# A decoder's self attention: loop body of two steps for eight, transposed rows kept whole in SBUF, values' product beside the projection

## The chip, the cores and the metric

One core of one Trainium2 chip runs the kernel. The metric is the device time of one execution in microseconds; lower is better.

## The reference

The reference is a decoder of six sublayers on x of shape (64, 128, 128) in float32, each followed by a layer norm. Only the first one is touched here:

```python
x = _layernorm(x + _L0_attn_ref(x, L0_attn_q_weight, L0_attn_v_weight, L0_attn_out_w, L0_attn_out_b), axis=-1)
...
def _L0_attn_ref(x, q_weight, v_weight, out_w, out_b):   # x: (tbm); 16 heads of 8
    scale = 1.0 / math.sqrt(head_dim)
    q = jnp.einsum('tbm,mhd->tbhd', x, q_weight)
    k = jnp.einsum('tbm,mhd->tbhd', x, q_weight)
    squared_dist = qq[:, None] + kk[None, :] - 2.0 * qk
    attn_weights = jax.nn.softmax(-squared_dist * scale, axis=1)
    A = jnp.einsum('mhd,nhd->hmn', q_weight, q_weight) * scale
    PXA = jnp.einsum('tsbh,sbhm->tbhm', attn_weights, jnp.einsum('tbm,hmn->tbhn', x, A))
    PXAV = jnp.einsum('tbhm,mhd->tbhd', PXA, v_weight).reshape(x.shape[0], x.shape[1], -1)
    return PXAV @ out_w.T + out_b
```

The attention runs over axis 0, so each of the 128 positions of axis 1 is a problem of its own with 64 tokens. The other five sublayers (cross attention, a mixture of experts between gated layers, linear attention, a second cross attention, and a block on selected tokens) follow.

## The kernel before

build runs one stage after another, each in a block of its own with its own semaphores: phase_a (self attention), phase_b (cross attention), phase_c, phase_d, phase_e, phase_f, with norm_rows in between. In a block each engine has its own instruction stream, written by hand, and the streams wait for each other by semaphores: done(eng, sem, n) waits until the n-th piece of work is counted.

phase_a takes two positions in a step (j = 0 and 1), N = 64 steps. Steps (line 63) makes the loop of each engine: a straight head from step -ahead to first, a hardware loop (Fori) whose body holds `unroll` steps, and a straight tail. The stage before has Steps(N, 2, 4, 8, unroll=8) (line 160): a head of steps -2 to 7, six passes of eight steps (8 to 55), a tail. In the loop n is a register, s a constant.

In step n TensorE issues, in this order (lines 351 to 363):

- scores(n), L320: 32 small matmuls into the four banks of ps_s,
- turn_back(n - 3), L340: a transpose of o,
- project(n + 2), L306: four matmuls, xT against the projections, into ps_q,
- attend(n - 1), L332: 16 matmuls of the exponentials against the block-diagonal values vbd, into av,
- values(n + 1), L311: one matmul that has xT as its stationary side and val as its moving side, into ps_v,
- output(n - 3), L347: four matmuls.

A float32 matmul shows as two records of load and matmul in the profile, a transpose as one.

ScalarE, in step n: values (L270, ps_v into vbd, two copies of 64x128), back (L277), exps (L263), features (L256, L257: lin and sqr from ps_q). VectorE: normalize (L391, L394), residual (L400, adds ps_out onto xa), operands (L385, L387: ka and qa), spread (L404, statistics). GpSimd adds the output's bias to xa (L244), which waits for no other engine but for the arrival of x.

SP's queue: xT lies in SBUF as a ring of two chunks of four steps. SP issues chunk 0 (L211), x of the first eight steps (L214), chunk 1, the rest of x (L216, 3.5 MB). Each further chunk waits until values has used up the one before the last (L219). Behind chunk 2 it issues the weights of later stages (L223), then, between the chunks, the stores of finished rows to the DRAM tensor sums (L202, after r_sb) and their way back into X in the layout of the other stages (L207, after the stores' landing). TensorE waits for a chunk in project (L303).

Other places that the prediction speaks of: phase_b's loop holds four steps (line 449, unroll=4); its scores (L571) read b_mb at an address from a register. phase_d's loop holds two steps (line 1146).

Of the kernel before, what the change touches and what calls it, by code (L numbers as in the profile page):

```python
# [18 lines left out]
ACT = mybir.ActivationFunctionType  # L19
AX = mybir.AxisListType  # L20

B, S, D = 64, 128, 128
SC = 77
H, HD = 16, 8
# [31 lines left out]
def done(eng, sem, n, per=1):  # L56

    if isinstance(n, int) and n < 0:
        return
    eng.wait_ge(sem, n * per + per)  # L60
# [92 lines left out]
def phase_a(nc, st, dram, later):  # L153
# [3 lines left out]
    N = S // 2  # L157
    CH = 4
    C = N // CH
    plan = Steps(N, 2, 4, 8, unroll=8)  # L160
    FIRST = 8
    with ExitStack() as ctx:
        f = Frame(nc, ctx, "a")
        xT = f.sb("xT", [D, 2 * CH, 128])
        xa = f.sb("xa", [128, N, D])
# [23 lines left out]
            "back_in", "later_in", "vec", "var_sb", "std_sb", "m_sb", "m_ps", "mean_sb")  # L189
        x_in = f.sems("x_in0", "x_in1")  # L190
        block = f.block()
# [4 lines left out]
        @block.sync  # L196
        def _(sp):
            def store(part):
                sp.wait_ge(r_sb, part.stop)
                for j in range(2):  # L200
                    dst = sums[2 * part.start + j:2 * part.stop:2].rearrange("n t d -> t n d")
                    sp.dma_start(dst, xa[64 * j:64 * j + 64, part, :]).then_inc(stored, 16)  # L202

            def bring(i, part):
                sp.wait_ge(stored, 32 * (i + 1))
                rows = slice(2 * part.start, 2 * part.stop)
                sp.dma_start(st.X[rows], sums[rows]).then_inc(back_in, 16)  # L207

            def chunk(c):
                at = CH * (c % 2)  # L210
                sp.dma_start(xT[:, at:at + CH, :], dram["xT"][:, CH * c:CH * c + CH, :]).then_inc(x_in[c % 2], 16)  # L211

            chunk(0)
            sp.dma_start(xa[:, 0:FIRST, :], dram["x"][:, 0:FIRST, :]).then_inc(first_in, 16)  # L214
            chunk(1)
            sp.dma_start(xa[:, FIRST:N, :], dram["x"][:, FIRST:N, :]).then_inc(landed, 16)  # L216
            parts = [slice(8 * i, 8 * i + 8) for i in range(N // 8 - 1)] + [slice(N - 8, N - 4), slice(N - 4, N)]
            for c in range(2, C):
                sp.wait_ge(v_ps, CH * (c - 1))  # L219
                chunk(c)  # L220
                if c == 2:
                    for dst, src in later:
                        sp.dma_start(dst, src).then_inc(later_in, 16)  # L223
                if c >= 4 and c % 2 == 0:
                    store(parts[(c - 4) // 2])
                if c >= 5 and c % 2 == 1:
                    bring((c - 5) // 2, parts[(c - 5) // 2])
            for i in range((C - 4) // 2, len(parts)):
                store(parts[i])
                bring(i, parts[i])  # L230
            sp.wait_ge(back_in, 16 * len(parts))
            sp.wait_ge(later_in, 16 * len(later))

        @block.gpsimd
        def _(pool):
            nc.gpsimd.memset(mbd[:], 0.0).then_inc(cst, 1)
            nc.gpsimd.tensor_tensor(half[:], st.ident[:, 0:T], st.ident[:, T:2 * T], ALU.add).then_inc(cst, 1)
            pool.wait_ge(first_in, 16)

            def step(n, s):  # L240
                if isinstance(n, int) and n == FIRST - 1:
                    pool.wait_ge(landed, 16)
                if plan.has(n):
                    nc.gpsimd.tensor_tensor(xa[:, n, :], xa[:, n, :], st.w["a_outb"][:], ALU.add).then_inc(xb_sb, 1)  # L244
            plan.run(pool, step)

        @block.scalar
        def _(act):
            act.wait_ge(cst, 4)
            act.wait_ge(wv_ps, 2)  # L250
# [13 lines left out]

            def values(n, s):
                done(act, v_ps, n)
                done(act, av_ps, n - 2)
                for j in range(2):
                    rows = slice(64 * j, 64 * j + 64)
                    last = nc.scalar.activation(vbd[rows, s, :, j, 0:8], ps_v[rows, 0:128].rearrange("p (h d) -> p h d", d=HD),  # L270
                                                ACT.Copy)
                last.then_inc(v_sb, 1)

            def back(n, s):
# [3 lines left out]

            def step(n, s):
                if plan.has(n):  # L280
                    values(n, s % 2)
                if plan.has(n - 3):
                    back(n - 3, (s + 1) % 2)
                if plan.has(n):
                    exps(n, s % 2)
                if plan.has(n + 2):
                    features(n + 2, s % 2)
            plan.run(act, step)
# [4 lines left out]
        def _(pe):  # L293
# [4 lines left out]
            pe.wait_ge(wv_sb, 2)  # L298
            pe.wait_ge(cst, 4)

            def project(n, s):
                if s % CH == 0:
                    pe.wait_ge(x_in[s // CH], 2 * n + (16 - 8 * (s // CH)))  # L303
                done(pe, f_sb, n - 1)
                for g in range(G):
                    last = nc.tensor.matmul(ps_q[:, 128 * g:128 * g + 128], st.w["a_wq3"][:, g, :], xT[:, s, :], start=True, stop=True)  # L306
                last.then_inc(q_ps, 1)

            def values(n, s):
                done(pe, v_sb, n - 1)  # L310
                nc.tensor.matmul(ps_v[:, 0:128], xT[:, s, :], val[:], start=True, stop=True).then_inc(v_ps, 1)  # L311

# [38 lines left out]
            def step(n, s):  # L351
                if plan.has(n):
                    scores(n, s % 2)
                if plan.has(n - 3):
                    turn_back(n - 3, (s + 1) % 2)
                if plan.has(n + 2):
                    project(n + 2, (s + 2) % 8)
                if plan.has(n - 1):
                    attend(n - 1, (s + 1) % 2)
                if plan.has(n + 1):  # L360
                    values(n + 1, (s + 1) % 8)
                if plan.has(n - 3):
                    output(n - 3, (s + 1) % 2)
            plan.run(pe, step)
# [6 lines left out]
        def _(dve):  # L371
# [10 lines left out]
            def operands(n, s):  # L382
# [4 lines left out]
                nc.vector.tensor_tensor(qa[:, s].rearrange("p g t -> p (g t)"), lin[:, s], sqr[:, s], ALU.min).then_inc(k_sb, 1)  # L387

            def normalize(n, s):
                done(dve, av_ps, n)  # L390
# [15 lines left out]
            def step(n, s):  # L406
                if plan.has(n - 2):
                    normalize(n - 2, s % 2)
                if plan.has(n - 4):
                    residual(n - 4, s % 2)  # L410
                if plan.has(n + 1):
                    operands(n + 1, (s + 1) % 2)
                if plan.has(n - 4):
                    spread(n - 4, s % 2)
            plan.run(dve, step)
# [2062 lines left out]
```

## Time and profile before

| | us |
|---|---|
| median of 3 runs | 2343.16 |
| lowest and highest of them | 2318.5, 2344.09 |
| the profiled execution, its own time | 2310.75 |
| its span | 2308.9 |
| outside the span | 1.85 |
| TensorE busy in the span | 2041.5 |
| VectorE, ScalarE, GpSimd busy | 1396.2, 1131.4, 778.0 |

The span runs from the first to the last instruction of the profiled execution; all times of rows count from its start. PE is TensorE's matmuls, PEld its weight loads (beside the matmuls), DVE is VectorE, ACT is ScalarE, POOL is GpSimd, SPq is the queue of SyncE. The granted clock is given as a share of full speed: 1.00 is 2.4 GHz, 0.50 is 1.2 GHz. "issue" as a releaser is time in which an engine waited for nothing that the profile shows.

### The profile page before, as it was taken

The page shows a single profiled execution, that of the slowest core. Times are in us where ns is not written, and L with a number is a line of the kernel's source. Part 1 is how long each engine was busy: PE and PEld are TensorE (multiplying, and loading weights), DVE is VectorE, ACT ScalarE, POOL GpSimd, SP SyncE. Part 2 cuts the span into 40 slices and gives each one's busy share as a digit, 9 for nine tenths or more (in the row PEclk, how much of TensorE's full clock was granted, in tenths as well). Part 3 has the DMA queues.
Part 4 walks back from the last instruction along what each step waited for, and adds up shares of the span by engine and source line. Part 5 has one row for each costly group of instructions (what it writes and reads, how often), then busy time and mean ns, then how long its engine had stood idle before and what let it go on. Part 6 is the DMA issues. An engine that isn't in the chain of part 4 may idle for free. (4 is left out here: it accounts for less than half of the span.)

```text
span 2308.9 us, 51980 instructions
## 1 busy us (share of the span) xinstructions
PE 2041.5 (88%) x18311; PEld 1448.8 (63%) x18311; DVE 1396.2 (60%) x2715; ACT 1131.4 (49%) x2183; POOL 778.0 (34%) x680
## 2 busy tenths in 40 slices
PE   7879995999997999999997999999999999963763
PEld 6768783766665444444443775448988988952542
DVE  4544346999994454455543993336666666666665
ACT  5655554888884333333333662334555555551223
POOL 5000004666662333333333440004444444433020
PEclk9998676999998999999999998999999999985766
DMA  6221122000000411111110004753223223220002
GB/s 210 45 45 35 39 39 68 9 7 8 7 4 31 161 47 64 73 73 73 61 50 37 1 0 182 306 233 95 79 80 90 79 80 90 79 65 19 1 1 73
DMA packets 126560, 158.22 MB, mean 69 GB/s; under 512 B 6796, under 2 KB 112268, under 8 KB 116748
## 3 DMA queue, kind: packets, MB, share of 16 engines
q1 hardware_dynamic: 125852, 155.74, 20.9%
q8 instruction: 99, 1.62, 0.3%
q10 hardware_dynamic: 576, 0.59, 0.1%
q14 instruction: 33, 0.27, 0.0%
HBM read 107.26 MB, written 49.05 MB: 68 GB/s over the span
## 5 line engine op out<-in xcount | busy, mean ns | idle before, releaser
L1461 POOL TENSOR_TENSOR e_pn<-e_p,e_rc 128x1232 f32<-128x1232 f32 x64 | 219.2, 3424 | 229.8 <-DVE e_rc L1689 229.8
L831 POOL TENSOR_TENSOR c_gu<-c_tb,c_sg 128x512 f32<-128x512 f32 x128 | 161.9, 1265 | 331.6 <-PE c_ps_y L876 166.2
L965 ACT ACTIVATE c_sg<-c_ps_a 128x512 f32<-128x512 f32 x160 | 95.5, 597 | 239.3 <-PE c_ps_b L861 239.1
L1614 ACT ACTIVATE EW<-e_ps 128x512 f32<-128x512 f32 (+1 forms) x192 | 99.9, 523 | 167.2 <-PE e_ps L1535 167.2
L1546 PE MATMUL e_ps<-e_vo,EW 128*128 128x128 f32 x1280 | 173.8, 275 | 2.8 <-DVE X L1694 1.8
L652 ACT ACTIVATE b_pT<-b_ps_t 77x512 f32<-77x512 f32 x256 | 144.8, 590 | 58.9 <-PE b_ps_t L584 54.2
L1686 DVE TENSOR_REDUCE e_rs<-e_p 128x16 f32<-128x1232 f32 x64 | 91.9, 1436 | 134.1 <-ACT e_p L1607 134.1
L1515 PE MATMUL e_ps<-cT,e_g 128*128 (+1 forms) x1024 | 166.8, 296 | 5.2 <-ACT EW L1601 5.2
L860 PE MATMUL c_ps_a<-c_h,w_c_w 128*128 128x512 f32 x320 | 167.0, 604 | 0.0
L861 PE MATMUL c_ps_b<-c_h,w_c_w 128*128 128x512 f32 x320 | 164.3, 595 | 0.0
L876 PE MATMUL c_ps_y<-c_gu,w_c_w 128*128 128x512 f32 x320 | 163.3, 592 | 0.5 <-POOL c_gu L831 0.5
L1546 PEld LDWEIGHTS e_ps<-e_vo,EW 128*128 128x128 f32 x1280 | 158.9, 192 | 3.6 <-issue 3.6
L1502 PE MATMUL e_ps<-EW,e_xT 128*128 128x308 f32 x512 | 149.5, 433 | 8.2 <-ACT EW L1601 8.2
L584 PE MATMUL b_ps_t<-identity,b_p 128*77 128x128 f32 x1024 | 149.0, 279 | 0.8 <-ACT b_pT L652 0.7
L524 POOL TENSOR_TENSOR b_p<-b_p,b_rc 128x1232 f32<-128x1232 f32 x64 | 143.9, 2249 | 10.0 <-DVE b_rc L695 9.3
L1515 PEld LDWEIGHTS e_ps<-cT,e_g 128*128 128x128 f32 x1024 | 141.9, 191 | 8.0 <-ACT EW L1601 7.9
L1039 DVE TENSOR_TENSOR c_tb<-c_ps_b,c_cb 128x512 f32<-128x512 f32 x128 | 88.0, 688 | 95.5 <-PE c_ps_b L861 95.4
L1601 ACT ACTIVATE EW<-e_ps 128x462 f32<-128x462 f32 (+1 forms) x192 | 98.5, 513 | 86.6 <-PE e_ps L1515 86.6
L1492 PE MATMUL e_ps<-e_wvo,cT 128*128 128x512 f32 (+1 forms) x312 | 136.8, 601 | 0.9 <-DVE e_g L1655 0.9
L584 PEld LDWEIGHTS b_ps_t<-identity,b_p 128*77 128x77 f32 x1024 | 119.1, 150 | 28.9 <-issue 26.2
L1502 PEld LDWEIGHTS e_ps<-EW,e_xT 128*128 128x128 f32 x512 | 92.2, 190 | 43.3 <-ACT EW L1601 8.3
L861 PEld LDWEIGHTS c_ps_b<-c_h,w_c_w 128*128 128x128 f32 x320 | 61.1, 191 | 77.2 <-issue 77.2
(381 smaller groups left out, 4386.1 us busy)
## 6 DMA issues: line engine op xcount, KB each, us to landing
e_vo<-vo_dram SPq DMA_DIRECT2D x64, 640.0 KB, 4.5
vo_dram<-e_vb SPq DMA_DIRECT2D x38, 1024.0 KB, 3.8
c_cb<-cb_dram SPq DMA_DIRECT2D x32, 1024.0 KB, 5.6
a_xT<-xT_dram SPq DMA_DIRECT2D x16, 256.0 KB, 3.8
out_dram<-X SPq DMA_DIRECT2D x8, 512.0 KB, 4.5
a_xa<-x_dram SPq DMA_DIRECT2D x1, 3584.0 KB, 13.1
sums_dram<-a_xa SPq DMA_DIRECT2D x14, 256.0 KB, 3.7
X<-sums_dram SPq DMA_DIRECT2D x7, 512.0 KB
```

The costliest lines, as they stand in the source:

```text
L524: nc.gpsimd.tensor_tensor(p[:, s], p[:, s], rc[:, s % 2].unsqueeze(2).to_broadcast([S, H, SC]), ALU.mult).then_inc(pn_sb, 1)
L584: last = nc.tensor.transpose(ps_t[:, j % 2, S * g:S * g + S], p[:, s, 4 * g + j, :], st.ident[:])
L652: nc.scalar.activation(pT[0:SC, s % 2, j].rearrange("p g q -> p (g q)"), ps_t[:, j % 2, :], ACT.Copy).then_inc(t_sb, 1)
L831: nc.gpsimd.tensor_tensor(gu[:, i % GR, :], tb[:, i % 2, :], sg[:, q, :], ALU.mult).then_inc(gp_sb, 1)
L860: nc.tensor.matmul(ps_a[:, bank, :], w1, rhs, start=True, stop=True)
L861: nc.tensor.matmul(ps_b[:, bank, :], w2, rhs, start=True, stop=True).then_inc(sem, 1)
L876: nc.tensor.matmul(ps_y[:, s, :], st.w["c_w2"][:, SEQ[i], :], gu[:, i % GR, :], start=i == 0, stop=i == U - 1).then_inc(y_ps, 1)
L1461: nc.gpsimd.tensor_tensor(pn[:, s % 2, 0:SC, :], p[:, s % 2].rearrange("p h k -> p k h"), rc[:, s % 2].unsqueeze(1).to_broadcast([S, SC, H ...
L1492: nc.tensor.matmul(ps[0:rows(m), 4 * (m % 2) + j, :], st.cT[:, VC * m:VC * m + rows(m)], wvo[:, 512 * j:512 * j + 512], start=True, stop=T ...
L1502: last = nc.tensor.matmul(ps_s[:, i, 0:4 * SC], xT[:, s, :], kk[:, s // 2, 4 * i:4 * i + 4, s % 2, :], start=True, stop=True)
L1515: last = nc.tensor.matmul(ps_k[:, (h - a) * 2 * SC:(h - a + 1) * 2 * SC], g[:, 8 * (s % 2) + h, :], pair, start=True, stop=True)
L1546: last = nc.tensor.matmul(ps_y[:, 0:D], pT[:, s % 2, j, :], vo[:, s, j, :], start=j == 0, stop=j == PC - 1)
```

## The change

The stage's plan becomes Steps(N, 2, 4, 6): a head of steps -2 to 5, 28 passes of two steps (6 to 61), a tail. xT holds all 64 steps in SBUF; SP issues x and xT in three parts each, then the weights of later stages, and after that only stores and their way back. project reads xT at an address from a register. A matmul's stationary side stays at a fixed address: GpSimd copies the step's columns of xT into a ring of two, xv (columns, counted by xv_sb), and values reads that. TensorE's values moves ahead of attend, beside the projection. The copies of ps_v into vbd move from ScalarE to VectorE, behind normalize. TensorE waits for both first parts before it starts, and for all of x and xT ahead of step 5's projection; ScalarE's wait for cst goes.

```diff
--- before.py
+++ after.py
@@ -155,13 +155,12 @@
 
     G, R, T = 4, 4, B
     N = S // 2
-    CH = 4
-    C = N // CH
-    plan = Steps(N, 2, 4, 8, unroll=8)
+    plan = Steps(N, 2, 4, 6)
     FIRST = 8
     with ExitStack() as ctx:
         f = Frame(nc, ctx, "a")
-        xT = f.sb("xT", [D, 2 * CH, 128])
+        xT = f.sb("xT", [D, N, 128])
+        xv = f.sb("xv", [D, 2, 128])
         xa = f.sb("xa", [128, N, D])
         lin = f.sb("lin", [128, 2, G * 128])
         sqr = f.sb("sqr", [128, 2, G * 128])
@@ -187,7 +186,7 @@
             "cst", "wv_ps", "wv_sb", "first_in", "landed", "q_ps", "f_sb", "k_sb", "v_ps", "v_sb", "s_ps",
             "p_sb", "av_ps", "rec_sb", "o_sb", "oT_ps", "oT_sb", "out_ps", "xb_sb", "r_sb", "st_sb", "stored",
             "back_in", "later_in", "vec", "var_sb", "std_sb", "m_sb", "m_ps", "mean_sb")
-        x_in = f.sems("x_in0", "x_in1")
+        (xv_sb,) = f.sems("xv_sb")
         block = f.block()
         sums = dram["sums"]
         feat = st.w["a_feat"]
@@ -206,28 +205,15 @@
                 rows = slice(2 * part.start, 2 * part.stop)
                 sp.dma_start(st.X[rows], sums[rows]).then_inc(back_in, 16)
 
-            def chunk(c):
-                at = CH * (c % 2)
-                sp.dma_start(xT[:, at:at + CH, :], dram["xT"][:, CH * c:CH * c + CH, :]).then_inc(x_in[c % 2], 16)
-
-            chunk(0)
-            sp.dma_start(xa[:, 0:FIRST, :], dram["x"][:, 0:FIRST, :]).then_inc(first_in, 16)
-            chunk(1)
-            sp.dma_start(xa[:, FIRST:N, :], dram["x"][:, FIRST:N, :]).then_inc(landed, 16)
+            for part, sem in ((slice(0, FIRST), first_in), (slice(FIRST, N // 2), landed), (slice(N // 2, N), landed)):
+                sp.dma_start(xT[:, part, :], dram["xT"][:, part, :]).then_inc(sem, 16)
+                sp.dma_start(xa[:, part, :], dram["x"][:, part, :]).then_inc(sem, 16)
+            for dst, src in later:
+                sp.dma_start(dst, src).then_inc(later_in, 16)
             parts = [slice(8 * i, 8 * i + 8) for i in range(N // 8 - 1)] + [slice(N - 8, N - 4), slice(N - 4, N)]
-            for c in range(2, C):
-                sp.wait_ge(v_ps, CH * (c - 1))
-                chunk(c)
-                if c == 2:
-                    for dst, src in later:
-                        sp.dma_start(dst, src).then_inc(later_in, 16)
-                if c >= 4 and c % 2 == 0:
-                    store(parts[(c - 4) // 2])
-                if c >= 5 and c % 2 == 1:
-                    bring((c - 5) // 2, parts[(c - 5) // 2])
-            for i in range((C - 4) // 2, len(parts)):
-                store(parts[i])
-                bring(i, parts[i])
+            for i, part in enumerate(parts):
+                store(part)
+                bring(i, part)
             sp.wait_ge(back_in, 16 * len(parts))
             sp.wait_ge(later_in, 16 * len(later))
 
@@ -235,18 +221,23 @@
         def _(pool):
             nc.gpsimd.memset(mbd[:], 0.0).then_inc(cst, 1)
             nc.gpsimd.tensor_tensor(half[:], st.ident[:, 0:T], st.ident[:, T:2 * T], ALU.add).then_inc(cst, 1)
-            pool.wait_ge(first_in, 16)
+            pool.wait_ge(first_in, 32)
+
+            def columns(n, s):
+                done(pool, v_ps, n - 2)
+                nc.gpsimd.tensor_copy(xv[:, s, :], xT[:, n, :]).then_inc(xv_sb, 1)
 
             def step(n, s):
-                if isinstance(n, int) and n == FIRST - 1:
-                    pool.wait_ge(landed, 16)
+                if isinstance(n, int) and n == plan.first - 1:
+                    pool.wait_ge(landed, 64)
+                if plan.has(n + 2):
+                    columns(n + 2, s)
                 if plan.has(n):
                     nc.gpsimd.tensor_tensor(xa[:, n, :], xa[:, n, :], st.w["a_outb"][:], ALU.add).then_inc(xb_sb, 1)
             plan.run(pool, step)
 
         @block.scalar
         def _(act):
-            act.wait_ge(cst, 4)
             act.wait_ge(wv_ps, 2)
             nc.scalar.activation(val[:], ps_out[:, 0:128], ACT.Copy, scale=0.5 * c2).then_inc(wv_sb, 1)
 
@@ -262,29 +253,18 @@
                 done(act, av_ps, n - 2)
                 nc.scalar.activation(p[:, s], ps_s[:, :, 0:256], ACT.Exp, scale=c2).then_inc(p_sb, 1)
 
-            def values(n, s):
-                done(act, v_ps, n)
-                done(act, av_ps, n - 2)
-                for j in range(2):
-                    rows = slice(64 * j, 64 * j + 64)
-                    last = nc.scalar.activation(vbd[rows, s, :, j, 0:8], ps_v[rows, 0:128].rearrange("p (h d) -> p h d", d=HD),
-                                                ACT.Copy)
-                last.then_inc(v_sb, 1)
-
             def back(n, s):
                 done(act, oT_ps, n)
                 done(act, out_ps, n - 2)
                 nc.scalar.activation(oT[:, s, :], ps_oT, ACT.Copy).then_inc(oT_sb, 1)
 
             def step(n, s):
-                if plan.has(n):
-                    values(n, s % 2)
                 if plan.has(n - 3):
-                    back(n - 3, (s + 1) % 2)
-                if plan.has(n):
-                    exps(n, s % 2)
+                    back(n - 3, 1 - s)
+                if plan.has(n):
+                    exps(n, s)
                 if plan.has(n + 2):
-                    features(n + 2, s % 2)
+                    features(n + 2, s)
             plan.run(act, step)
             act.wait_ge(var_sb, 1)
             nc.scalar.activation(mstd[:], mv[:], ACT.Sqrt).then_inc(std_sb, 1)
@@ -297,18 +277,18 @@
             nc.tensor.matmul(ps_out[:, 0:128], st.w["a_wqT"][:], cbd[:], start=True, stop=True).then_inc(wv_ps, 1)
             pe.wait_ge(wv_sb, 2)
             pe.wait_ge(cst, 4)
-
-            def project(n, s):
-                if s % CH == 0:
-                    pe.wait_ge(x_in[s // CH], 2 * n + (16 - 8 * (s // CH)))
+            pe.wait_ge(first_in, 32)
+
+            def project(n):
                 done(pe, f_sb, n - 1)
                 for g in range(G):
-                    last = nc.tensor.matmul(ps_q[:, 128 * g:128 * g + 128], st.w["a_wq3"][:, g, :], xT[:, s, :], start=True, stop=True)
+                    last = nc.tensor.matmul(ps_q[:, 128 * g:128 * g + 128], st.w["a_wq3"][:, g, :], xT[:, n, :], start=True, stop=True)
                 last.then_inc(q_ps, 1)
 
             def values(n, s):
+                done(pe, xv_sb, n)
                 done(pe, v_sb, n - 1)
-                nc.tensor.matmul(ps_v[:, 0:128], xT[:, s, :], val[:], start=True, stop=True).then_inc(v_ps, 1)
+                nc.tensor.matmul(ps_v[:, 0:128], xv[:, s, :], val[:], start=True, stop=True).then_inc(v_ps, 1)
 
             def scores(n, s):
                 done(pe, k_sb, n)
@@ -350,17 +330,19 @@
 
             def step(n, s):
                 if plan.has(n):
-                    scores(n, s % 2)
+                    scores(n, s)
                 if plan.has(n - 3):
-                    turn_back(n - 3, (s + 1) % 2)
+                    turn_back(n - 3, 1 - s)
+                if isinstance(n, int) and n == plan.first - 1:
+                    pe.wait_ge(landed, 64)
                 if plan.has(n + 2):
-                    project(n + 2, (s + 2) % 8)
+                    project(n + 2)
+                if plan.has(n + 1):
+                    values(n + 1, 1 - s)
                 if plan.has(n - 1):
-                    attend(n - 1, (s + 1) % 2)
-                if plan.has(n + 1):
-                    values(n + 1, (s + 1) % 8)
+                    attend(n - 1, 1 - s)
                 if plan.has(n - 3):
-                    output(n - 3, (s + 1) % 2)
+                    output(n - 3, 1 - s)
             plan.run(pe, step)
             pe.wait_ge(m_sb, 4)
             for i in range(2):
@@ -386,6 +368,15 @@
                                                in1=sqr[:, s], op0=ALU.mult, op1=ALU.min)
                 nc.vector.tensor_tensor(qa[:, s].rearrange("p g t -> p (g t)"), lin[:, s], sqr[:, s], ALU.min).then_inc(k_sb, 1)
 
+            def values(n, s):
+                done(dve, v_ps, n)
+                done(dve, av_ps, n - 2)
+                for j in range(2):
+                    rows = slice(64 * j, 64 * j + 64)
+                    last = nc.vector.tensor_copy(vbd[rows, s, :, j, 0:8],
+                                                 ps_v[rows, 0:128].rearrange("p (h d) -> p h d", d=HD))
+                last.then_inc(v_sb, 1)
+
             def normalize(n, s):
                 done(dve, av_ps, n)
                 nc.vector.reciprocal(rec[:], av[:, :, :, 8]).then_inc(rec_sb, 1)
@@ -405,13 +396,15 @@
 
             def step(n, s):
                 if plan.has(n - 2):
-                    normalize(n - 2, s % 2)
+                    normalize(n - 2, s)
+                if plan.has(n):
+                    values(n, s)
                 if plan.has(n - 4):
-                    residual(n - 4, s % 2)
+                    residual(n - 4, s)
                 if plan.has(n + 1):
-                    operands(n + 1, (s + 1) % 2)
+                    operands(n + 1, 1 - s)
                 if plan.has(n - 4):
-                    spread(n - 4, s % 2)
+                    spread(n - 4, s)
             plan.run(dve, step)
             done(dve, st_sb, N - 1)
             me, cve = st.STATS[:, :, 1], st.STATS[:, :, 2]
```

## Rows read from the trace of the kernel before

**Rows 1.** The page, parts 1 and 2: engines, and TensorE's clock in 40 slices

```profile
PE 2041.5 (88%) x18311; PEld 1448.8 (63%) x18311; DVE 1396.2 (60%) x2715; ACT 1131.4 (49%) x2183; POOL 778.0 (34%) x680
...
PEclk9998676999998999999999998999999999985766
```

**Rows 2.** Sums by stretch: busy us (instructions), granted clock, DMA share, GB/s

```profile
54.01:86.41 32.40, 32.40 (x922) 28.29 (x920) 18.55 (x48) 23.84 (x49) 0.00 (x0) 1.00 0.26 54
92.61:98.02 5.41, 5.41 (x116) 4.75 (x116) 0.55 (x2) 3.13 (x6) 0.00 (x0) 0.68 0.02 6
172.55:184.21 11.66, 11.66 (x231) 10.16 (x231) 2.87 (x8) 6.12 (x12) 0.00 (x0) 0.62 0.02 4
254.96:303.57 48.61, 48.61 (x805) 42.05 (x805) 14.46 (x38) 22.42 (x42) 0.00 (x0) 0.50 0.08 19
54.01:335.22 281.21, 251.62 (x6098) 219.15 (x6096) 122.79 (x318) 160.94 (x319) 0.00 (x0) 0.82 0.21 41
439.62:460.65 21.03, 19.93 (x256) 14.61 (x257) 19.47 (x24) 17.12 (x35) 14.25 (x16) 1.00 0.03 7
```

**Rows 3.** Waits, 54.01 to 335.22 us: us in total, times, longest

```profile
PE a_ps_s L320 <- issue: 29.6, 6, 6.5
```

**Rows 4.** Timeline of TensorE: start us, us, instruction, [idle before it <-releaser]

```profile
36.76 0.33 PE L320 MATMUL a_ps_s<-a_qa,a_ka 32*64 32x64 f32 x4 [0.96 <-issue]
...
44.64 0.65 PE L306 MATMUL a_ps_q<-a_xT,w_a_wq 128*128 128x128 f32 x3 [2.69 <-issue]
...
85.79 0.66 PE L347 MATMUL a_ps_out<-w_a_outw,a_oT 128*64 128x128 f32 x8
92.61 0.70 PE L320 MATMUL a_ps_s<-a_qa,a_ka 32*64 32x64 f32 x27 [6.16 <-issue]
```

**Rows 5.** DMA queues, 54 to 336 us: packets, MB, share

```profile
q8 instruction: 57, 0.93, 1.6%
```

**Rows 6.** DMA queues, 500 to 660 us: the only queue listed

```profile
q1 hardware_dynamic: 2160, 1.18, 3.1%
```

**Rows 7.** Timeline, second stage and fourth stage

```profile
449.35 0.29 POOL L531 COPY b_vpad<-CTX 77x128 f32 x1
...
449.99 0.38 PEld L571 LDWEIGHTS b_ps_s<-b_mb,b_identb 128*128 128x128 bf16 x4 [0.21 <-issue]
449.99 0.70 PE L571 MATMUL b_ps_s<-b_mb,b_identb 128*128 x4
...
1294.79 0.42 DVE L1311 TENSOR_TENSOR d_v<-d_ps_p,w_d_bqkv 128x256 f32<-128x256 f32 x1 [0.28 <-issue]
```

**Rows 8.** Groups of GpSimd by form, 7 to 51 us: count, busy us, mean ns

```profile
L244 POOL TENSOR_TENSOR a_xa<-a_xa,w_a_outb 128x128 f32 x48 | 24.4, 546 | 0.0
```

**Rows 9.** Groups of all engines by form, 54.01 to 86.41 us

```profile
L385 DVE SCALAR_TENSOR_TENSOR a_ka<-a_lin,w_a_feat,a_sqr 128x512 f32<-128x512 f32 x8 | 6.0, 751 | 0.0
...
L387 DVE TENSOR_TENSOR a_qa<-a_lin,a_sqr 128x512 f32<-128x512 f32 x8 | 5.5, 683 | 0.0
...
L394 DVE TENSOR_TENSOR a_o<-a_ps_av,a_rec 128x128 f32<-128x128 f32 x8 | 2.3, 291 | 0.5
```

**Rows 10.** Groups of VectorE by form, 22 to 49 us

```profile
L387 DVE TENSOR_TENSOR a_qa<-a_lin,a_sqr 128x512 f32<-128x512 f32 x6 | 5.4, 898 | 0.0
L385 DVE SCALAR_TENSOR_TENSOR a_ka<-a_lin,w_a_feat,a_sqr 128x512 f32<-128x512 f32 x5 | 4.5, 909 | 0.0
```

**Rows 11.** Timeline of the start, and DMA issues of 7 to 27 us

```profile
7.50 0.43 SPq L214 DMA_DIRECT2D a_xa<-x_dram  x1
...
8.45 0.43 SPq L216 DMA_DIRECT2D a_xa<-x_dram  x1
...
10.81 2.08 PE L306 MATMUL a_ps_q<-a_xT,w_a_wq 128*128 128x128 f32 x8 [1.71 <-ACT a_val L251]
...
a_xa<-x_dram SPq DMA_DIRECT2D x1, 3584.0 KB, 13.1
...
a_xa<-x_dram SPq DMA_DIRECT2D x1, 512.0 KB, 3.9
```

More of the change, by code:

```diff
@@ L279, in step @@
             def step(n, s):
+                if plan.has(n - 3):
+                    back(n - 3, 1 - s)
                 if plan.has(n):
-                    values(n, s % 2)
-                if plan.has(n - 3):
-                    back(n - 3, (s + 1) % 2)
-                if plan.has(n):
-                    exps(n, s % 2)
+                    exps(n, s)
                 if plan.has(n + 2):
-                    features(n + 2, s % 2)
+                    features(n + 2, s)
             plan.run(act, step)
```

## The prediction

> **What bounds the kernel now.** I read the page of the profile first: TensorE is busy for 88% of the span and its granted clock sits at full speed in most slices, with dents [rows 1]. The changed code is the first stage alone, which ends at about 350 us. Of it I read, in this order, the sums by stretch, the waits, the timeline at one turn of the loop, and the DMA queues. In an undisturbed turn of the loop eight steps take 32.40 us, TensorE is busy for all of it, and VectorE needs 18.55 us, ScalarE 23.84 us, GpSimd nothing [rows 2]. So a step costs 32.40 / 8 = 4.05 us and TensorE sets it. From the start of step 8's scores (54.01 us) to that of step 61's (335.22 us) there are 53 steps in 281.2 us, where 53 x 4.05 = 214.7 us would do. The other 66.5 us are what this change can be about:
>
> - 29.6 us are idle time of TensorE ahead of the scores (L320), six times, longest 6.5 us, put down to "issue": no engine is waited for [rows 3]. The timeline has one of them at the loop's turn: output's matmuls (L347) begin at 85.79 us, the next step's scores at 92.61 us, idle 6.16 us [rows 4]. Six passes have five turns back; the sixth gap (1.1 us) lies in the straight code behind the loop.
> - 66.5 - 29.6 = 36.9 us are steps at half clock. After that turn one step took 5.41 us at a mean clock of 0.68; after the third, two steps took 11.66 us; after the fifth, seven steps took 48.61 us, 6.94 each, at 0.50 throughout (1.2 GHz in place of 2.4), with TensorE never idle [rows 2].
>
> Why a turn stalls is in the DMA queues. From 54 to 336 us the queue q8 of kind "instruction" brought 57 packets with 0.93 MB, 16.3 KB each, 57 / 53 = 1.08 a step [rows 5]. So TensorE's code of the whole stretch, loop included, is fetched anew in every pass: a body of eight steps is 8.6 packets and isn't there when the branch goes back. In the second stage's loop, from 500 to 660 us, no instruction packet appears at all [rows 6]. A turn of that loop (four of its steps, 21.03 us) runs 256 matmuls and 257 weight loads, 513 [rows 2]. Two steps of self attention run a quarter of 922 + 920, so 460. By that the new body (about 2.2 packets of code) is no larger than one that stays resident.
>
> **The turns.** 28 passes of two steps have 27 turns back where there were five. The five old ones and the gap behind the loop go: -29.6 us. What a short turn costs: the fourth stage also loops over two steps, and there VectorE idles 0.28 us for "issue" at a turn [rows 7]. Here the branch is TensorE's own, but matmuls already issued (output's, 0.6 us, and some of attend's) should cover as much. That is inferred. I take 0 for TensorE; were all 0.28 us exposed, 27 x 0.28 = 7.6 us. Below nothing it can't be, since 4.05 us is all matmul work.
>
> **The clock.** With the gaps gone the drops behind them go: -36.9 us. This is a choice: the clock was back within one step, within two, and in one case not within seven [rows 2], and the drop in the straight head stays (below). If one new drop of the long sort occurs, eight steps at 6.94 us give back 8 x 2.89 = 23 us.
>
> **TensorE's step.** Matmuls are the same, with values (L311) ahead of attend (L332) in place of behind it: nothing. The projection now reads xT at an address from a register. The second stage's L571 does that with b_mb; its weight load shows 0.21 us of idle "issue" ahead of it with no gap in the matmuls [rows 7]. So 0 to 0.21 us a step; I take 0.10, as only one transpose stands between the scores and the projection to hide it: 53 x 0.10 = +5.3 us (0 to 11). values also waits for xv_sb now, with output and attend queued behind it. GpSimd's copy for step n+1 is released by values of n-1, almost two steps before its use, and costs 0.3 to 0.5 us (its COPY of 77x128 took 0.29 us [rows 7], its add 0.55 [rows 8]): nothing.
>
> **VectorE takes the values' copies from ScalarE.** Two of 64x128 from PSUM. The nearest row is L394, 128x128 out of PSUM at 291 ns [rows 9]. So +0.58 us at most on 18.55 / 8 = 2.32 us: 2.9 us. Its long operations were slower while GpSimd worked without pause: L385 909 and L387 898 ns [rows 10] against 751 and 683 [rows 9]. GpSimd now works up to 1.0 us in a step of 4.05 (copy and add, which was done by 50 us before), so a quarter of that 0.37 us, +0.1. VectorE has 3.0 of 4.05 us. Its chain begins at the end of attend, which moves later by the time of values' two records, and the order holds one round of this chain in a step, so 4.05 - 3.0 leaves it 1 us of room. Nothing on the path; were the cover gone, each 0.1 us costs 5.3 us over 53 steps. ScalarE gets the time of its two copies free, which nobody waits for.
>
> **The head and the queue.** Before, TensorE needed 256 KB of xT to start; now it waits for first_in = 32, xT and x of eight steps, 1 MB. The 512 KB of x, issued at 7.50 us behind the first 256 KB, landed in 3.9 us, and 3584 KB, issued at 8.45 us, in 13.1 us [rows 11]: 4.7 MB (with two transfers of 256 KB) between 7.1 and 21.6 us, 0.33 MB a us. One more 256 KB is 0.8 us: ready near 12.2 us in place of the start at 10.81 [rows 11]: +1.4 us. landed = 64 wants all 8.4 MB of x and xT: 8.4 / 0.33 = 25.5 us, near 33 us, and step 5's projection, which waits for it with everything behind it on TensorE, comes near 37: nothing (up to +8 us if the queue goes slower). The weights for later stages stand behind these transfers in SP's queue and end where they did. SP's stores and bringing back lose their places between chunks; they wait for r_sb and stored alone, and the last one follows step 63 as before: nothing. Code, though, is fetched beside this traffic: TensorE stood for 0.96 and 2.69 us in mid-group in steps 5 and 6 while the transfers ran [rows 4]. They now run without a break from 7 to 55 us, over more of the head's fetches, so I add 2 us (-7 to +10: the loss of the old head may also go). Head: +3.4 us.
>
> **The sum.** The profiled execution took 2310.75 us (span 2308.9). 2310.75 - 29.6 - 36.9 + 5.3 + 3.4 = 2252.95, say 2253 us. Against the median of the runs, 2343.16, that is -3.8%; against the profiled execution, which is the shortest of all, -2.5%. The spread of those runs (2310.75 to 2344) is about one long stretch at half clock, which fits the same cause, so I expect the new median at the sum, not 32 us above it.
>
> **Rivals.**
> 1. Code misses at every turn. If the body of 2.2 packets does not stay, each of 27 turns pays a gap of (29.6 - 1.1) / 5 = 5.7 us and at least one slowed step, 5.41 - 4.05 = 1.4 us: +192 us, 2445 us. Against it: the body of 513 instructions that runs from 500 to 660 us without a packet. For it: that loop may lie luckily. The Trainium skill, "Runtime: NRT & Kernel Launch", section "Instruction fetch mechanics", says that the code memory holds only two lines of 256 instructions and that a taken branch whose target is outside must wait for a fetch; a body of over 460 would straddle three such lines, and this is that rival's time. The same section also gives TensorE room for 2048. The trace agrees with the second. 5%.
> 2. The other side, the clock: the wait for landed or a late fetch in step 5 or 6 stops TensorE, the clock falls to 1.2 GHz, and the loop, which has no event left that would shift anything, stays there. Each such step costs 6.94 - 4.05 = 2.89 us. The change saves 57.8 us, so it turns from 57.8 / 2.89 = 20 steps on; all 53 give 2253 + 153 = 2406 us. For it: seven steps in a row stayed at half clock with TensorE never idle [rows 2]. Against: every stretch of the loop did come back at last. 20 steps or more: 5%. A shorter one, 4 to 19 steps, gives 2265 to 2308 us: 10%.
> 3. The step grows. If VectorE's chain or the register address decides and a step takes 4.4 us: +0.35 x 53 - 5.3 = +13 us, 2266 us. 12%.
> That the change doesn't do what it says I rule out: the body is plainly shorter.
>
> **How the numbers follow.** Forecast 68%, its own range 2238 to 2265 (no register cost -5, head's old losses gone -7; landed +8, turns +8 not all at once). Case 3 12%, short slow stretch 10%, long one 5%, code misses 5%. The range for 8 in 10: low end 2234; the high end takes in case 3 and most of the short slow stretch: 2288. Faster by over 2%, about what a measurement of this kernel can tell from no change: all of the forecast, nearly all of case 3, some of the short stretch, 0.80; within 2%: 0.12; slower by over 2%: the ends of cases 1 and 2, 0.08.
>
> **What would show it.** Right: no idle "issue" over 1 us ahead of L320's successor between steps 8 and 61; instruction packets on q8 near zero from about 60 to 280 us; a pair of steps at 8.1 to 8.4 us with TensorE busy throughout and clock 1.00; phase ends near 290 us in place of 350. Wrong: a gap each second step with two packets beside it (1), clock 0.5 through many passes (2), TensorE waiting for k_sb, xv_sb or v_sb (3), a gap of several us at step 5 (landed).

## The result, and the profile of the kernel after

The kernel after takes 2233.73 us (median of 4 runs, 2230.0 to 2235.13), the kernel before 2330.83 us in the same comparison (4 runs, 2315.44 to 2344.09): a ratio of 0.958, 95% interval 0.950 to 0.966. It is faster, by more than forecast: 2253 us was the forecast and 2234 the low end of its range. In a later comparison on another chip the ratio was 0.966 (0.961 to 0.970). The profiled execution took 2235.13 us (span 2233.3).

The page, engines and TensorE's clock in 40 slices, answering [rows 1]:

```profile
PE 1994.2 (89%) x18311; PEld 1415.0 (63%) x18311; DVE 1424.3 (64%) x2843; ACT 1104.0 (49%) x2055; POOL 793.1 (36%) x744
...
PEclk7999969999989999999999989999999999975766
```

As many matmuls take 47.3 us less of TensorE's busy time. Part of that is the clock: the dents of slices 4 to 6 are gone (the 6 of the seventh, where the second stage starts, now stands in the sixth), and the first slice is worse than before, 7. Sums by stretch, answering [rows 2] (the head from the first projection to the scores of step 7; 200 us from there; two steps, one by one):

```profile
12.23:60.03 47.80, 40.01 (x765) 35.68 (x765) 18.62 (x47) 20.83 (x29) 6.11 (x18) 0.71 0.77 267
60.03:260.00 199.97, 199.97 (x6087) 180.72 (x6085) 147.62 (x423) 137.64 (x211) 37.38 (x106) 1.00 0.19 32
60.03:63.77 3.74, 3.74 (x118) 3.38 (x116) 2.79 (x8) 2.23 (x4) 0.71 (x2) 1.00 0.03 7
63.77:67.59 3.82, 3.82 (x117) 3.45 (x115) 2.79 (x8) 2.94 (x5) 0.71 (x2) 1.00 0.00 0
```

Column two is TensorE, and it equals the stretch: from 60 to 260 us it never waits, at clock 1.00. But a step isn't the 4.05 us of before; it is 3.74 or 3.82 in turn, 7.56 for two. Scores of step 8 begin at 63.77 us and those of step 61 at 264.49: 200.7 us for 53 steps, where it had been 281.2.

TensorE's waits from 12 to 290 us, answering [rows 3] (us in total, times, longest), and the instruction queue from 60 to 260 us, answering [rows 5]:

```profile
PE a_ps_s L300 <- issue: 5.8, 4, 2.7
PE a_ps_v L349 <- DVE a_mbd L429: 3.8, 1, 3.8
PE a_ps_q L285 <- DMA a_xa<-x_dram: 3.2, 1, 3.2
```

```profile
q8 instruction: 1, 0.02, 0.0%
```

57 packets of code have become one, and the four "issue" gaps that are left all lie in the straight head. The timeline has the longest of them, and one step of the loop, answering [rows 4]:

```profile
38.76 0.78 PE L300 MATMUL a_ps_s<-a_qa,a_ka 32*64 32x64 f32 x48
42.25 0.52 PE L300 MATMUL a_ps_s<-a_qa,a_ka 32*64 32x64 f32 x16 [2.71 <-issue]
...
60.03 0.91 PE L300 MATMUL a_ps_s<-a_qa,a_ka 32*64 32x64 f32 x64
60.87 0.33 PE L320 MATMUL a_ps_s<-identity,a_o 128*128 128x128 f32 x1
61.04 1.06 PE L285 MATMUL a_ps_q<-a_xT,w_a_wq 128*128 x8
61.93 0.39 PE L291 MATMUL a_ps_v<-a_val,a_xv 128*128 128x128 f32 x2
62.25 1.11 PE L312 MATMUL a_ps_av<-a_vbd,a_p 128*64 128x18 f32 x32
63.20 0.64 PE L327 MATMUL a_ps_out<-w_a_outw,a_oT 128*64 128x128 f32 x8
63.77 0.91 PE L300 MATMUL a_ps_s<-a_qa,a_ka 32*64 32x64 f32 x64
...
264.49 0.91 PE L300 MATMUL a_ps_s<-a_qa,a_ka 32*64 32x64 f32 x64
```

Read the form behind the operand names: 32*64 for the scores, 128*128 for the transpose, the projection and values, 128*64 for attend and output. In this order the form changes three times a step. With values behind attend, as before, it changes five times. The prediction read past that.

The difference to the forecast closes: the 53 steps took 200.7 us in place of 53 x 4.15 = 220.0 (-19.2); scores of step 8 began at 63.77 in place of 54.01 + 3.4 = 57.4 (+6.4); from step 61's scores to the end it was 2233.3 - 264.5 = 1968.8 in place of 2308.9 - 335.2 = 1973.7 (-4.9). Together -17.7 us, and 2235.13 - 2252.95 is -17.8; the rest is rounding.

### The profile page after: what moved, and what is told of

Same layout as the page of the kernel before. It is cut to its first block and busy times, and to the rows that moved or that the text cites. A ratio compares the mean times of both kernels' runs of the same rounds, so it can differ in the third digit from the quotient of the medians.

```text
span 2233.3 us, 52645 instructions
## 1 busy us (share of the span) xinstructions
PE 1994.2 (89%) x18311; PEld 1415.0 (63%) x18311; DVE 1424.3 (64%) x2843; ACT 1104.0 (49%) x2055; POOL 793.1 (36%) x744
```

## The experiments

Each time is the median of the runs of that kernel. The kernel before, timed beside them, took 2313.6, 2326.8, 2306.9 and 2315.9 us in the four groups; it scatters by some 50 us from run to run, so kernels are compared with each other where their own runs scatter less.

**Values behind attend again (order_back).** TensorE's order alone is put back; the kernel after otherwise.

```diff
-                if plan.has(n + 1):
-                    values(n + 1, 1 - s)
                 if plan.has(n - 1):
                     attend(n - 1, 1 - s)
+                if plan.has(n + 1):
+                    values(n + 1, 1 - s)
```

> The changed kernel with values behind attend again, all else kept. In the changed kernel a step takes 3.74 or 3.82 us, against 4.05 before. Theory A, a change of the form of tile from one group to the next (128*128, 128*64, 32*64) costs TensorE time, and values beside the projection saves two of them: the step goes back to about 4.08 us, 62 steps x 0.3 = +19 us, 2252 us. Rival B, the step is shorter for another reason (copies moved to VectorE, xv's ring, no chunk waits): step stays at 3.78 us, 2234 us.

2265.79 us (2252.67 to 2274.72). Sums of two steps and of a stretch behind the head, and the timeline of one step:

```profile
138.00:142.05 4.05, 4.05 (x117) 3.54 (x116) 2.79 (x9) 2.62 (x4) 0.71 (x3) 1.00 0.01 0
142.05:146.21 4.16, 4.16 (x117) 3.61 (x116) 2.79 (x9) 2.60 (x4) 0.71 (x3) 1.00 0.00 0
54.99:103.62 48.63, 48.63 (x807) 42.06 (x805) 20.29 (x56) 19.05 (x28) 4.91 (x14) 0.50 0.13 22
```

```profile
139.01 1.06 PE L285 MATMUL a_ps_q<-a_xT,w_a_wq 128*128 x8
140.00 1.11 PE L312 MATMUL a_ps_av<-a_vbd,a_p 128*64 128x18 f32 x32
141.04 0.49 PE L291 MATMUL a_ps_v<-a_val,a_xv 128*128 128x128 f32 x2
141.46 0.66 PE L327 MATMUL a_ps_out<-w_a_outw,a_oT 128*64 128x128 f32 x8
```

The step is back at 4.05 us. By starts, the projection has 0.99 us to itself (0.89 in the kernel after) and attend 1.04 (0.95): both now stand ahead of a change of form. values, which now has a change on both sides, has 0.42 (0.32). So the order is worth 0.31 us a step, 16 us in 53.

The weight loads show where the 0.1 us goes. PEld rows give the load of each group, first three groups of the kernel after, then three of the step of order_back above:

```profile
61.82 0.30 PEld L291 LDWEIGHTS a_ps_v<-a_val,a_xv 128*128 128x128 f32 x2
62.24 1.01 PEld L312 LDWEIGHTS a_ps_av<-a_vbd,a_p 128*64 128x64 f32 x32
63.17 0.42 PEld L327 LDWEIGHTS a_ps_out<-w_a_outw,a_oT 128*64 128x64 f32 x8
```

```profile
140.00 1.01 PEld L312 LDWEIGHTS a_ps_av<-a_vbd,a_p 128*64 128x64 f32 x32
141.04 0.30 PEld L291 LDWEIGHTS a_ps_v<-a_val,a_xv 128*128 128x128 f32 x2
141.46 0.42 PEld L327 LDWEIGHTS a_ps_out<-w_a_outw,a_oT 128*64 128x64 f32 x8
```

Between groups of one form the next group's first load starts ahead of its matmuls: values' at 61.82 us for matmuls at 61.93, output's at 63.17 for 63.20. Behind a change it starts together with them (62.24 and 62.25 us; 140.00, 141.04 and 141.46 us in order_back), so it is no longer covered by the group before.

The total is 32 us longer, though: the third row shows seven steps of 6.95 us at clock 0.50, in a loop without a gap.

**The same edit in the kernel before (before_order).** Eight steps a body and everything else as before, values ahead of attend.

> The kernel before with values ahead of attend alone; loop of eight steps and ring of chunks kept. Theory A: an undisturbed step takes 3.75 us in place of 4.05, 64 x 0.3 = 19 us less than the kernel before. Rival B: step 4.05, no difference. Turns keep their gaps of some 5.5 us in both.

2275.47 us (2272.67 to 2276.96), ratio to before 0.983 (0.979 to 0.988). Waits from 54 to 298 us, five steps, and the step behind a turn's gap:

```profile
PE a_ps_s L320 <- issue: 31.3, 6, 5.9
```

```profile
54.77:73.48 18.71, 18.71 (x577) 16.91 (x576) 11.53 (x31) 14.86 (x31) 0.00 (x0) 1.00 0.23 46
90.61:97.13 6.52, 6.52 (x116) 5.85 (x116) 0.55 (x2) 3.22 (x6) 0.00 (x0) 0.50 0.02 5
```

The turns' gaps stay (31.3 us against 29.6), and the step is 18.71 / 5 = 3.74 us. From step 8 to step 61 it is 242.9 us: 198.2 of steps, 31.3 of gaps, and 13.4 at a low clock where before had 36.9. The gain, 38 us, is twice what was expected: by the two profiles 16.4 of steps and 23.5 of clock, less 1.7 of longer gaps.

**One change of form more, and another order with three.** values_last (project, attend, output, values) has four changes a step; output_first (project, values, output, attend) has three, as the kernel after, but attend last.

> The changed kernel with the order project, attend, output, values: forms 128*128, 128*64, 128*128, then the scores' 32*64, one change of form more than the changed kernel, one fewer than order_back. Theory A: step 3.78 + 0.15 = 3.93 us, 2243 us. Rival C, only the nearness of values to the projection counts (same operand side, same buffer): as order_back, 4.08 us and 2252 us. Rival B: 3.78 us.

> The changed kernel with the order project, values, output, attend: as many changes of form as the changed kernel (output and attend are both 128*64). If the number of changes sets the step: 3.74 to 3.82 us, 2234 us. If attend right behind values is what helps: 3.9 us or more, 2243 us. A wait for the transposed o (oT), now needed 1 us earlier, could add to either and would show as a wait for ScalarE.

2245.92 us and 2236.4 us (2 runs each). Two steps of values_last, then two of output_first:

```profile
134.41:138.35 3.94, 3.94 (x117) 3.46 (x116) 2.88 (x8) 2.62 (x4) 0.71 (x2) 1.00 0.00 0
138.35:142.37 4.02, 4.02 (x117) 3.53 (x116) 2.88 (x8) 2.60 (x4) 0.71 (x2) 1.00 0.00 0
```

```profile
134.76:138.47 3.71, 3.71 (x119) 3.48 (x116) 2.79 (x8) 2.50 (x5) 0.96 (x2) 1.00 0.21 39
138.47:142.25 3.78, 3.78 (x118) 3.55 (x115) 2.79 (x8) 2.70 (x5) 0.88 (x2) 1.00 1.06 188
```

Three changes 3.71 to 3.74, four 3.94, five 4.05 (the longer step of each pair left aside).

**Form or place (order_back_halves).** The old place behind attend, but the product in attend's form: two products of 64 columns for one of 128.

```diff
-                nc.tensor.matmul(ps_v[:, 0:128], xv[:, s, :], val[:], start=True, stop=True).then_inc(v_ps, 1)
+                for j in range(2):
+                    half_v = nc.tensor.matmul(ps_v[64 * j:64 * j + 64, 0:128], xv[:, s, 64 * j:64 * j + 64], val[:], start=True, stop=True)
+                half_v.then_inc(v_ps, 1)
```

> The kernel after with the values' product behind attend again (as in order_back), but made as two products whose stationary operand is 64 columns wide, so that it has the 128*64 form of attend and output beside it. That is one product more a step, 0.07 to 0.1 us. Theory A, the step's length follows the number of changes of form (three changes 3.74 us, four 3.94, five 4.05): three changes are left, so the step is 3.74 + 0.1, 3.80 to 3.87 us, and the time about 2240 us. Theory B, it is the place that costs: values behind attend gives PE attend's or the normalizing's wait, or a drain of ps_v, whatever its form: the step is 4.05 + 0.1, 4.12 to 4.17 us, and the time about 2270 us.

2235.54 us (2233.7 to 2238.84), 30 us below order_back with one matmul a step more:

```profile
138.45:142.21 3.76, 3.76 (x119) 3.40 (x117) 2.79 (x9) 2.54 (x5) 0.70 (x3) 1.00 0.39 69
142.21:146.06 3.85, 3.85 (x120) 3.45 (x118) 2.80 (x9) 2.72 (x5) 0.71 (x3) 1.00 1.20 205
```

That settles it: the form is what costs, not the place nor a wait on attend. Nor is it only that a load of 128 columns is longer than one of 64: attend's load is of 64 columns in both orders, and behind the projection in order_back it starts late as well. The Trainium skill, "TensorEngine Tiling (Array Packing)", section "Key Properties", states that a change of tiling mode, unlike one of tile within a mode, drains TensorE. The traces agree, in that no load starts ahead across a change, and give the price: 0.1 to 0.2 us a change in groups of this size (0.20 from three changes to four, 0.11 from four to five).

**The register address (fixed_address).** Every second step is 0.08 us longer, at the projection. Here the projection reads the first two steps of xT over and over, at fixed addresses. It leaves out the other 62, so the output isn't that of the reference, while TensorE's matmuls keep their number and shape.

```diff
-xT[:, n, :], start=True, stop=True)
+xT[:, s, :], start=True, stop=True)
```

> The kernel after with project reading one of the first two tiles of xT (the step's parity) in place of tile n, so the projections, and the output, are those of two tiles repeated. Nothing of TensorE in the loop then takes an address from a register. Every second step of the kernel after is 0.08 us longer than the other, at its project. Theory A, that is the calculation of the register address: all steps are 3.74 us, and the time is 2 us shorter. Theory B, that is the turn of the loop itself (the jump): every second step stays 3.82 us, and the time is the same within 1 us.

2230.47 us (2226.71 to 2233.13).

```profile
131.78:135.52 3.74, 3.74 (x117) 3.38 (x116) 2.79 (x8) 2.63 (x5) 0.71 (x2) 1.00 0.00 0
135.52:139.26 3.74, 3.74 (x117) 3.38 (x116) 2.79 (x8) 2.60 (x5) 0.71 (x2) 1.00 0.34 60
```

The longer step is gone with the address; the turn itself costs nothing. The address costs 0.04 us a step on average, 2 us in all; the total, 3 us lower, is within what these kernels scatter.

**Who copies (act_values).** The two copies of ps_v go back to ScalarE, and ScalarE waits for cst again.

> The changed kernel with the two copies of ps_v into vbd on ScalarE again. Theory, neither ScalarE nor VectorE is on the path: same step, 2234 us. Rival, moving them is what shortened the step: step 3.9 to 4.1 us, 2245 to 2255 us.

2240.41 us (2236.18 to 2244.64, 2 runs). The steps are the same within 0.02 us, and the gaps in the head are 6.7 us in place of 5.8. The move of the copies changes nothing in the step.

**Is it the short body? (unroll8, unroll6).** The kernel after with eight, or six, steps a body (and the loop from step 8, or 6).

> The changed kernel with a body of eight steps again (head of 8 for 6 steps), whole xT and order kept. Theory, code is fetched anew as 8.6 packets don't stay: five gaps of 5.5 to 6 us at the turns with two instruction packets each and slower steps behind them, 2234 + 29 + 7 to 37 = 2270 to 2300 us, steps between turns 3.74 us. Rival, the old turns waited for the ring of chunks or their bookkeeping: no gaps, 2234 us.

> The changed kernel with a body of six steps, some 6.5 packets of code (1.08 a step), 9 passes. Theory, TensorE's code memory holds about eight packets and the body of eight steps was just too long: no gap at the turns, steps of 3.74 to 3.8 us, no instruction packets in the loop after its first pass, 2234 us. Rival, anything above two or three packets is fetched anew: gaps of 5 to 6 us at 8 turns and packets in every pass, 2234 + 8 x 7 = 2290 us.

unroll8 took 2297.27 us (2287.95 to 2302.46, 10 runs), unroll6 2244.69 us (2 runs). unroll8's waits of TensorE and its instruction queue from 56 to 286 us:

```profile
PE a_ps_s L302 <- DVE a_qa L372: 15.1, 5, 3.3
PE a_ps_s L302 <- issue: 10.7, 5, 2.8
```

```profile
q8 instruction: 51, 0.84, 1.6%
```

Code is fetched anew in every pass again. Each pass has two gaps, one in the middle of the scores of the body's seventh step, one at the turn. The one at the turn is put down to VectorE, but it isn't VectorE's: at the first turn TensorE stands from 97.2 to 100.5 us, and the operands for these scores were ready at 95.7 us. It is the branch. For unroll6, the queue from 60 to 250 us and one turn of six steps:

```profile
q8 instruction: 2, 0.03, 0.1%
```

```profile
90.48:113.08 22.60, 22.60 (x692) 20.40 (x691) 16.73 (x49) 15.33 (x24) 4.24 (x12) 1.00 0.28 46
```

By 8.6 packets for eight steps [rows 5], six steps are 6.5 packets of 16.3 KB: they stay, eight steps' do not. The Trainium skill, "Runtime: NRT & Kernel Launch", section "Instruction fetch mechanics", holds both two lines of 256 instructions and room for 2048 on TensorE. The turn of six steps has 692 matmuls and 691 weight loads, 1383 instructions without a fetch: the larger room is what the trace agrees with; the two lines it contradicts. unroll6's total isn't lower than that of the kernel after because it has a gap of 3.06 us behind its loop, where the code is straight again, with the clock down after it.

**The head (late_weights).** The weights of the later stages, 2 MB and more behind x and xT in SP's queue, are issued when step 8's values are done.

```diff
+            sp.wait_ge(v_ps, 9)
             for dst, src in later:
                 sp.dma_start(dst, src).then_inc(later_in, 16)
```

> The changed kernel with the weights of later stages issued by SP only after nine values' products, when the loop runs. In the changed kernel the straight head stood four times for its own code (1.28, 1.44, 2.71, 0.35 us) and then ran at half clock until 57 us. Theory, the transfers beside it delay the fetches: the last two gaps (42 and 49 us) go, those at 26 and 34 us, under x and xT, stay; step 8 begins 4 to 10 us earlier than 60.0 us, 2224 to 2230 us. Rival, the fetches are slow in any case: 2234 us.

2223.94 us (2223.41 to 2224.94). It was repeated beside the kernel after on one chip:

> The kernel after itself, unchanged, so that it stands on the same chip beside the two others. Both theories: steps 3.74 and 3.82 us, 5 to 6 us of gaps in the straight head, full clock from about 57 us, 2230 to 2236 us.

> late_weights once more beside the kernel after. Theory A, the later stages' weights delay TensorE's code in the head and with it keep the clock low: 8 to 12 us below after_again in every round, 2221 to 2226 us. Theory B, the difference was that between two chips: the same within 3 us.

2236.03 us for the kernel after (2228.71 to 2236.53), 2223.9 for this (2223.33 to 2224.68): 12 us, and no run of one overlaps with the other. Waits from 12 to 60 us, and the sums from 37 to 60 us:

```profile
PE a_ps_s L301 <- issue: 1.8, 1, 1.8
```

```profile
37.00:60.00 23.00, 23.00 (x708) 20.79 (x706) 16.74 (x48) 14.96 (x24) 4.11 (x13) 1.00 0.22 53
```

One gap in place of four, full clock from 37 us; in the second pair two gaps with 1.6 us in place of four with 8.9. The gap near 34 us, which was expected to stay under the transfers of x and xT, went or shrank too (0.46 us at 31 us). This is the fastest kernel of the study. late_unroll4, the same with a body of four steps, wasn't better:

> late_weights with a body of four steps in place of two (loop from n = 8). Theory A, the extra 0.08 us comes once a turn and the body (4.3 packets) stays resident: the long step comes every fourth step, 1 us less in the steps, no gaps, 2 more steps of straight code ahead of the loop; 2221 to 2226 us. Theory B, only the body of two steps and the body of six stay resident by luck of their alignment: a gap of 3 to 6 us at some turns, 2240 us or more.

2240.18 us (2233.75 to 2240.61). Its steps are as expected (15.08 us for four), but it has a gap of 2.96 us at 66 us, which neither theory had foreseen: the time is near theory B's, but its gaps at the turns did not come. It lies in step 10, in the first pass of the loop that begins with step 8, so this code comes for the first time, and beside the weights, which SP issues from 50.46 us on.

**Why the clock stayed low for so long (order_back_late).** order_back and late_weights together.

> order_back (values behind attend) with the later stages' weights issued late. It tells apart why order_back kept the half clock until 107 us where the kernel after was at full clock from 57. Theory A, the long stretch follows from the gaps in the head (2.8 and 3.3 us) and the order only lengthens each step: without these gaps the clock is full by about 45 us, as in late_weights, and the time is that of late_weights + 53 x 0.31 = 2240 us, within 4. Theory B, with the order of values behind attend the clock comes back late whatever the gaps: a stretch at half clock of 5 to 10 steps (15 to 30 us more) appears behind the one gap near 27 us, 2255 to 2270 us, or times that spread by over 15 us between runs.

2241.06 us (2237.57 to 2243.92), 17.2 us above late_weights_again on the same chip; 53 x 0.31 is 16.4. The head and the stretch that was slow in order_back:

```profile
26.00:48.00 22.00, 20.71 (x619) 18.10 (x615) 14.19 (x40) 12.61 (x19) 4.03 (x12) 1.00 0.11 42
48.00:107.00 59.00, 59.00 (x1641) 51.60 (x1643) 40.20 (x115) 37.97 (x59) 9.91 (x28) 1.00 0.52 135
```

With no gap over 1.0 us the old order runs at full clock from 26 us on. The old order alone doesn't bring the slow stretch; in the profiles it stands behind longer gaps only.

## Why the prediction was wrong

The step that failed is the first sentence of "TensorE's step": the matmuls are the same, with values ahead of attend in place of behind it, so "nothing". It is -0.31 us a step, 16.4 us in 53, nearly the whole miss. A second one, the head, missed by 6.4 us the other way, and 4.9 us less behind the loop made up for most of that. That these two nearly cancel is chance. I had counted instructions and durations and not looked at the form beside each. The row was there to read: a matmul's mean in a group says nothing of the change between groups; that shows only in the distance from one group's start to the next one's, and in where the weight loads start.

- **The turns**: right. The five gaps are gone, one packet of code in 200 us, and a turn costs nothing; unroll8 brings gaps and packets back with the body alone. That a resident loop is what made it so is shown; rival 1 is out.
- **The clock**: right in its size, -36.9 us, for the loop (1.00 throughout). The cause was half told: before_order gets 23.5 us of it back by the order alone, with all its gaps. In the profiles a slow stretch stands behind a gap, and with the old order one of them went on for seven steps (in [rows 2] and in order_back; the others of [rows 2] took one or two), with the new one none for more than about two. So the -36.9 us hangs on the order too, which the forecast didn't see: order_back has the short loop and no gap in it, and still lost seven steps to the half clock. Rival 2's condition, a gap in the head, occurred; its stretch didn't in the kernel after, and did in order_back.
- **The register address**: a size. 0.10 us a step was taken, 0.04 measured: 2.1 us for 5.3.
- **Values waiting for xv_sb, VectorE's copies**: right. The copies cost 0.58 us as worked out, VectorE has 2.79 us of a step, and act_values shows no difference. Rival 3 is out.
- **The head**: a size. It starts at 12.23 us as forecast, and landed costs nothing. Late code and the half clock behind it cost 63.77 - 54.01 - 1.4 = +8.4 us, not +2. With the weights late, scores of step 8 begin at 53.14 us, 10.6 us sooner, and the total is 12 us less.
- **Behind the loop**: -4.9 us where nothing was forecast. From step 61's scores to step 63's it is 0.6, which fits the order; the other 4.3 us lie in stages that the change doesn't touch, and no run shows why.

In the sum: -16.4 for the order and -3.2 for the address (with rounding the -19.2 above), +6.4 in the head, -4.9 behind the loop.

## What to carry to other kernels

Write the form of each matmul group (rows*columns in the profile) beside the order of a loop whose bound is TensorE, and put like forms next to each other; each change saved gave 0.1 to 0.2 us here. A loop body whose code stays resident needs no fetch (six steps, 6.5 packets, did; eight, 8.6, did not), so size the body by its packets on the instruction queue. Straight code fetches beside your own DMAs: hold back transfers that nobody needs yet until the loop has made its first pass.

## What the runs showed that was not expected

- Behind gaps of 3.3 and 2.8 us in the head, TensorE ran another 52 us at 1.2 GHz without being idle once (order_back, from 55 to 107 us); the same code with no gap over 1.0 us ran at 2.4 GHz from 26 us on. What makes some stretches long and others one step long is not settled: with the new order they were short, about two steps at most, wherever TensorE had work throughout.
- The scatter of a kernel's time went with the order of two groups: 30 us between 11 runs of the kernel before (2292.82 to 2323.09, the two longest of 13 left out), 4.3 us between 4 of before_order, with as many gaps. That the order is the cause, through the length of the slow stretches, is likely and not shown.
- DMA traffic reaches TensorE's code: four gaps with 5.8 and 8.9 us in two profiles of a head that shared the queues with the weights, one of 1.8 us and two with 1.6 us in those without them.
